# A third state buffer in a scan, and three unequal groups of columns in a mixture of experts

## What was changed

In the first stage `hb` has three buffers, taken in the order 0, 1, 2, ..., and 1 for the last state. The wait for a free buffer goes from ahead of the first multiplication to ahead of the first scan, and `finish` is split: its first block stays in the middle of state 15, its second goes behind the state. The sixteen columns of the experts' four groups become groups of 28, 24 and 12 columns (31, 27 and 15 tiles). A list covers at most 16 columns, so the first group needs two lists before the first tile. Fetches begin at a group's third tile instead of its fourth and come at up to two columns a tile; of two sums in a tile, the first one's transposes stand ahead of the tile's second matmuls. The ring of fetched columns has five places where it had three.

```diff
-        dA, hb = (sb(n, [P, 2, MB, T]) for n in ("dA", "hb"))
+        dA, hb = sb("dA", [P, 2, MB, T]), sb("hb", [P, 3, MB, T])
+        TURN_OF = [0, 1, 2] * (NS // 3) + [1]
+        BACK = [next(k for k in range(1, NS) if TURN_OF[(n - k) % NS] == TURN_OF[n]) for n in range(NS)]
@@ scan (VectorE)
-                        if not (is_first(s) and n < 2):
-                            dve.wait_ge(hhi_s, g - 1)
-                            dve.wait_ge(save_s, g - 1)
                     for m in range(HM * h, HM * h + HM):
                         ...
                         dve.tensor_tensor(bank[:, DBU + m % 2], dtu[:, b, m], bank[:, B_BANK + n % 2], ALU.mult).then_inc(dbu_s, 1)
+                    if h == 0 and not (is_first(s) and n < BACK[n]):
+                        dve.wait_ge(hhi_s, g - BACK[n] + 1)
+                        dve.wait_ge(save_s, g - BACK[n] + 1)
                     for m in range(HM * h, HM * h + HM):
                         ...
-                        dve.tensor_tensor_scan(out=hb[:, n % 2, m], data0=dA[:, n % 2, m], data1=bank[:, DBU + m % 2],
+                        dve.tensor_tensor_scan(out=hb[:, TURN_OF[n], m], data0=dA[:, n % 2, m], data1=bank[:, DBU + m % 2],
@@ step (VectorE)
                             if n == 15:
-                                finish(s - 1)
+                                finish(s - 1, (0,))
                         scan(s, b, n, 1)
+                    if not first:
+                        finish(s - 1, (1,))
@@ experts
-GROUPS_T = 4
-GROUP_N = NB // GROUPS_T
-GROUP_TILES = 2 * GROUP_N * P // SLOT + EXPERTS - 1
+GROUP_SIZES = (28, 24, 12)
+GROUPS_T = len(GROUP_SIZES)
+GROUP_AT = [sum(GROUP_SIZES[:k]) for k in range(GROUPS_T + 1)]
+GROUP_TILES = [2 * n * P // SLOT + EXPERTS - 1 for n in GROUP_SIZES]
+TILE_AT = [sum(GROUP_TILES[:k]) for k in range(GROUPS_T + 1)]
+LIST_N = 16
+LISTS = [(gr, a, min(a + LIST_N, n)) for gr, n in enumerate(GROUP_SIZES) for a in range(0, n, LIST_N)]
+FIRST_LISTS = sum(gr == 0 for gr, a, b in LISTS)
-        XG, WB, YG = 4, 3, 3
+        XG, WB, YG = 4, 3, 5
-        def fetch_of(t):
-            gr, j = divmod(t, GROUP_TILES)
-            return (gr - 1) * GROUP_N + j - 3 if gr > 0 and 3 <= j < 3 + GROUP_N else None
+        FIRST, RATE = 2, 2
+        def fetches(t):
+            gr, j = place(t)
+            n = GROUP_TILES[gr] - FIRST - 1
+            if gr == 0 or not 0 <= j - FIRST < n:
+                return range(0)
+            size, at = GROUP_SIZES[gr - 1], GROUP_AT[gr - 1]
+            spread_n = min(size, RATE * n)
+            return range(at + (j - FIRST) * spread_n // n, at + (j - FIRST + 1) * spread_n // n)
+        def sums(t):
+            return fetches(t - 1) if t > 0 else range(0)
@@ tensor
-                list_of(0)
+                for p in range(FIRST_LISTS):
+                    list_of(p)
                 ...
                     if t + 1 < NT_:
                         up(t + 1)
+                    for c in sums(t)[:-1]:
+                        back(c)
                     down(t)
-                    if sum_of(t) is not None:
-                        back(sum_of(t))
+                    for c in sums(t)[-1:]:
+                        back(c)
@@ vector
-                    if sum_of(t) is not None:
-                        weigh(sum_of(t))
+                    for c in sums(t):
+                        weigh(c)
+                    for c in sums(t)[:-1]:
+                        add_residual(c)
                     add_bias(t)
```

More of the change, by code:

```diff
@@ L564, in save @@
                     act.wait_ge(scan_s, MB * (s * NS + n + 1))
-                    act.copy(state[:, b, n, :], hb[:, n % 2, :, T - 1]).then_inc(save_s, 1)
+                    act.copy(state[:, b, n, :], hb[:, TURN_OF[n], :, T - 1]).then_inc(save_s, 1)
                 def gelus(q, f0):
@@ L691, in join, with finish @@
                     dve.tensor_tensor(y2[:], bank[:, TURN:TURN + KB], yn[:, b], ALU.add).then_inc(y2_s, 1)
-                def finish(q):
+                def finish(q, blocks):
                     dve.wait_ge(res_s, q + 1)
-                    for ob in range(KB):
+                    for ob in blocks:
                         dve.wait_ge(dn_s, KB * q + ob + 1)
@@ L729, in _ @@
                 join(LAST, 1)
-                finish(LAST)
+                finish(LAST, range(KB))
 NB = M // P
@@ L808, in __init__ @@
         self.rows = nc.dram_tensor(f"{name}_rows", (M, C), F32, kind="Internal").ap()
-        self.slots = [nc.dram_tensor(f"{name}_slots{k}", (GROUP_SLOTS, C), F32, kind="Internal").ap() for k in range(GROUPS_T)]
+        self.slots = [nc.dram_tensor(f"{name}_slots{k}", (GROUP_TILES[k] * SLOT, C), F32, kind="Internal").ap() for k in range(GROUPS_T)]
 def rows(ap, n=P):
@@ L1741, in experts_phase @@
         field_b = sb("field_b", [P, 2, CH, NB], BF16)
[L1742 removed]
+        IN, OUT, COLS = 4, LIST_N // 4, MOST * SLOT_SUB
         num_b = sb("num_b", [P, 1, P, IN], BF16)
[L1744 removed]
+        col_b = sb("col_b", [P, max(GROUP_SIZES) // IN, 1, IN], BF16)
         part_f = sb("part_f", [P, 1])
[L1746 to L1748 removed]
+        lo1, hi1 = sb("lo1", [P, CH, OUT, P, IN], BF16), sb("hi1", [P, CH, OUT, COLS, IN], BF16)
+        hi2 = sb("hi2", [P, CH, OUT, 2, COLS, IN], BF16)
+        ids_f, ids = sb("ids_f", [P, GROUPS_T, COLS]), sb("ids", [P, GROUPS_T, COLS], I32)
         w_1, w_2 = sb("w_1", [P, WB, KB, FE]), sb("w_2", [P, WB, FEB, C])
@@ L1764, in experts_phase, with place, group_of, width @@
         QUADS = NB // SUB
-        def fetch_of(t):
-            gr, j = divmod(t, GROUP_TILES)
-            return (gr - 1) * GROUP_N + j - 3 if gr > 0 and 3 <= j < 3 + GROUP_N else None
[L1771 to L1775, removed]
+        def place(t):
+            gr = sum(t >= at for at in TILE_AT[1:GROUPS_T])
+            return gr, t - TILE_AT[gr]
+        def group_of(c):
+            return sum(c >= at for at in GROUP_AT[1:GROUPS_T])
+        def width(gr):
+            return GROUP_TILES[gr] * SLOT_SUB
+        FIRST, RATE = 2, 2
[9 more added lines that the diff above has]
+            return fetches(t - 1) if t > 0 else range(0)
+        in_time = [c for t in range(NT_) for c in fetches(t)]
+        late = range(len(in_time), NB)
+        assert in_time == list(range(len(in_time)))
         with nc.Block() as block:
@@ L1803, in _ @@
                     sp.wait_ge(yo_s, t + 1)
[L1804 to L1809, removed]
+                    sp.dma_start(g.slots[place(t)[0]].rearrange("(n u p) c -> n p u c", u=SLOT_SUB, p=P)[place(t)[1]], yo[:, t % 2]).then_inc(y_stored[t % 2], 16)
+                    for c in sums(t - 1) if t > 0 else ():
+                        after_sum(c)
+                for c in sums(NT_ - 1):
+                    after_sum(c)
+                for c in late:
                     after_sum(c)
@@ L1843, in fetch @@
                 def fetch(c):
-                    done = (c // GROUP_N + 1) * GROUP_TILES
-                    if c % GROUP_N == 0:
+                    gr = group_of(c)
+                    done = TILE_AT[gr + 1]
+                    if c == GROUP_AT[gr]:
                         pool.wait_ge(y_stored[0], 16 * ((done + 1) // 2))
@@ L1860, in _ @@
                         gather(t + XG)
-                    if fetch_of(t) is not None:
-                        fetch(fetch_of(t))
-                for c in late_fetches:
+                    for c in fetches(t):
+                        fetch(c)
+                for c in late:
                     fetch(c)
@@ L1873, in places, with list_of @@
                     pe.matmul(bank[:, UP + 1, 0:NB * EXPERTS], ones[:], chosen, start=True, stop=True).then_inc(within_s, 1)
[L1875 to L1878, removed]
+                def list_of(p):
+                    gr, lo_, hi_ = LISTS[p]
+                    pe.wait_ge(one_s, CH * (p + 1))
+                    pe.wait_ge(two_s, CH * 2 * (p + 1))
+                    if gr > 0 and lo_ == 0:
                         pe.wait_ge(idf_s, gr)
-                    last = CH * GROUP_N - 1
                     for k in range(CH):
-                        for n in range(GROUP_N):
+                        for n in range(hi_ - lo_):
                             o, i = divmod(n, IN)
-                            at = k * GROUP_N + n
-                            mm = pe.matmul(bank[:, TURN, 0:2 * GROUP_COLS], lo1[:, k, o, :, i], hi2[:, k, o, :, :, i],
-                                           start=at == 0, stop=at == last)
+                            mm = pe.matmul(bank[:, TURN, 0:2 * width(gr)], lo1[:, k, o, :, i], hi2[:, k, o, :, 0:width(gr), i],
+                                           start=k == 0 and lo_ + n == 0, stop=k == CH - 1 and lo_ + n == GROUP_SIZES[gr] - 1)
                     mm.then_inc(listed, 1)
@@ L1936, in _ @@
                 for t in range(NT_):
-                    if 0 < t < GROUPS_T:
-                        list_of(t)
-                    if t == GROUPS_T:
```

(72 more changed lines are left out.)

42 lines of the change are left out of this document (21 added, 21 removed).

## The program it belongs to

```python
# first stage, for every token t
h = exp(dt * A) * h + (dt * u)[:, :, None] * B[:, None, :]     # 512 channels, 16 states
y = einsum('bdn,bn->bd', h, C)
y2 = ((y + u * D) * silu(z)) @ W_out.T + yn
y3 = gelu(y2 @ W1.T + b1) @ W2.T + b2 + y2
# experts: the two best of four for every token
topk_s, topk_i = top_k(scores, 2);  w = softmax(topk_s)
for e in range(4):
    g = where(topk_i == e, w, 0).sum(-1)
    out += g[..., None] * (gelu(x @ W1[e] + b1[e]) @ W2[e] + b2[e])
```

## The kernel as it stood

| what | value |
|---|---|
| median of three runs | 5609.29 us (5607.81 to 5609.64) |
| profiled execution | 5606.85 us, span 5605.3 us |
| granted TensorE clock, mean | 0.858 |
| busy share of the span | PE 77%, DVE 74%, POOL 60%, ACT 46% |
| first stage, 150 to 2280 us: busy | PE 1816, DVE 1913, POOL 1880, ACT 1352 us, clock 0.89 |
| expert tiles, 5100 to 5500 us: busy | PE 400, DVE 174, POOL 186, ACT 121 us, clock 1.00 |
| end, 5560 to 5605 us: busy | PE 11, DVE 20, POOL 27, ACT 0 us, clock 0.50 |

### One profiled run, no edit

How to read it: one execution, slowest core, us unless ns; L and a number is a source line. 1 busy time by engine, 2 the same in 40 slices (tenths; PEclk the granted TensorE clock), 3 DMA queues, 4 the chain that set the end, 5 groups by cost and what they waited for, 6 DMA issues and landing times. The chain is left out here.

```text
span 5605.3 us, 60284 instructions
## 1 busy us (share of the span) xinstructions
PE 4294.7 (77%) x17206; PEld 2698.7 (48%) x17206; DVE 4150.2 (74%) x7063; ACT 2585.8 (46%) x4123; POOL 3366.2 (60%) x2151
## 2 busy tenths in 40 slices
PE   6788888888888888873675799955666276669997
PEld 2233333333333333352675688843554276558885
DVE  5998989888998898679786534446987987753444
ACT  5566666666666666362443233224325154423231
POOL 4988888888888888605885244430000488623444
PEclk7898899888988898985887899977878588879998
DMA  1111111111111111063000134442205400012444
GB/s 54 42 42 39 42 42 42 42 42 38 42 42 42 42 41 35 30 183 40 5 5 9 54 97 131 129 163 80 77 37 191 54 5 5 4 48 83 130 129 138
DMA packets 222655, 349.40 MB, mean 62 GB/s; under 512 B 78576, under 2 KB 127856, under 8 KB 220048
## 3 DMA queue, kind: packets, MB, share of 16 engines
q1 hardware_dynamic: 169616, 235.33, 13.8%
q0 software_dynamic: 52736, 110.67, 7.1%
HBM read 253.57 MB, written 92.31 MB: 62 GB/s over the span
## 5 line engine op out<-in xcount | busy, mean ns | idle before, releaser
L677 DVE TENSOR_TENSOR_SCAN mamba_hb<-mamba_dA,mamba_state,mamba_bank 128x512 f32<-128x512 f32 x1024 | 1251.9, 1264 | 24.0 <-ACT mamba_dA L560 24.0
L673 DVE TENSOR_TENSOR mamba_bank<-mamba_dtu,mamba_bank 128x512 f32<-128x512 f32 x1024 | 651.9, 682 | 134.6 <-ACT mamba_state L565 65.5
L1670 PE MATMUL g_edges_near_sum<-g_edges_rhs,g_edges_lo 128*128 128x160 f32 (+11 forms) x2368 | 489.2, 367 | 329.6 <-DVE g_edges_rhs L1511 219.9
L258 POOL TENSOR_TENSOR mamba_hc_hi<-mamba_hb,mamba_c_ring 128x1024 f32<-128x1024 f32 x256 | 602.6, 2354 | 171.7 <-DVE mamba_hb L677 171.4
L560 ACT ACTIVATE mamba_dA<-mamba_dt,mamba_a_neg 128x512 f32<-128x512 f32 x1024 | 654.8, 711 | 4.1 <-POOL mamba_dt L238 3.0
L376 PE MATMUL mamba_bank<-mamba_hc_lo,mamba_ident 128*128 128x512 f32 x1024 | 595.3, 711 | 68.8 <-POOL mamba_hc_lo L254 68.8
L1839 POOL DMA_INDIRECT g_experts_xg<-g_rows,g_experts_ids x304 | 307.7, 1012 | 563.8 <-PE g_experts_bank L1896 438.4
L262 POOL TENSOR_TENSOR mamba_y_hi<-mamba_y_hi,mamba_hc_hi 128x1024 f32<-128x1024 f32 x256 | 602.0, 2351 | 20.2
L254 POOL TENSOR_TENSOR mamba_hc_lo<-mamba_hb,mamba_c_ring 128x1024 f32<-128x1024 f32 x256 | 602.1, 2352 | 17.7 <-DVE mamba_hb L677 17.7
L1670 PEld LDWEIGHTS g_edges_near_sum<-g_edges_rhs,g_edges_lo 128*128 128x128 f32 x2368 | 431.4, 228 | 352.3 <-issue 225.7
L1907 PE MATMUL g_experts_bank<-g_experts_xs,g_experts_w 128*128 128x256 f32 x2432 | 554.9, 382 | 0.0
(11 more groups left out here) (395 smaller groups left out, 7539.0 us busy)
## 6 DMA issues: line engine op xcount, KB each, us to landing
mamba_c_ring<-mamba_c_rows SPq DMA_DIRECT2D x128, 512.0 KB, 3.5
g_slots<-g_experts_yo SPq DMA_DIRECT2D x152, 256.0 KB, 2.1
g_features_xt<-x SPq DMA_DIRECT2D x32, 512.0 KB, 4.1
g_features_ends<-in_L_ffn_edge_index SPq DMA_DIRECT2D x32, 512.0 KB, 3.6
g_rows<-g_features_by_token POOLq DMA_DIRECT2D x32, 512.0 KB, 4.2
g_experts_xt<-x SPq DMA_DIRECT2D x32, 512.0 KB, 5.1
kernels_mask<-in_L_conv_mask SPq DMA_DIRECT2D x12, 768.0 KB, 8.2
mamba_xt<-in_x SPq DMA_DIRECT2D x16, 512.0 KB, 3.8
```

Source lines behind the costliest of these rows:

```text
L258: pool.tensor_tensor(hc_hi[:], hb[:, n % 2, HM:MB], c, ALU.mult).then_inc(hhi_s, 1)
L673: dve.tensor_tensor(bank[:, DBU + m % 2], dtu[:, b, m], bank[:, B_BANK + n % 2], ALU.mult).then_inc(dbu_s, 1)
L677: dve.tensor_tensor_scan(out=hb[:, n % 2, m], data0=dA[:, n % 2, m], data1=bank[:, DBU + m % 2], initial=state[:, b, n, m:m + 1], op0=ALU. ...
L1670: mm = pe.matmul(near_sum[:, j, h0 * TW:h1 * TW], lo[:, q % BUFS, j * P:(j + 1) * P], rhs[:, q % BUFS, h0:h1].rearrange("p n c -> p (n c)" ...
```

## Timing with the edit

Faster: a run takes 1.0% less time than it did.

| | before | after |
|---|---|---|
| median | 5608.81 us (5607.81 to 5609.64, 4 runs) | 5554.16 us (5548.9 to 5557.95, 4 runs) |
| ratio | | 0.9900, 95% interval 0.9888 to 0.9911 |
| profiled execution | 5606.85 us, span 5605.3 | 5550.94 us, span 5549.3 |

What follows compares the result with a forecast made beforehand. It took VectorE, busy 1913 of 2130 us, to bound the first stage and nearly gapless matmuls the experts; 60 us there plus 42 us in both expert phases made 102 us, so 5507 us, range 5465 to 5550.

Steps and rivals of the forecast that it cites:

- The third buffer: First stage, VectorE: 20 us gained of the 65.5 us wait for the saved state, 10 us of GpSimd's 17.2 us product wait.
- The last addition: First stage, VectorE: two scans moved ahead cover most of 4.3 us per last addition, 60.4 us in 14 waits; 45 us gained.
- the deduction of 15 us: First stage: 15 us taken off the 75 us gain for what PE and GpSimd give back.
- the sum: First stage: gains of 20, 45 and 10 us make 75 us, less 15 us given back: 60 us.
- The experts: Both expert phases: 21 us net gain in each, 42 us together.
- a longer head: Each expert phase: first list covers 28 columns, not 16, before any tile starts, costing about 9 us.
- 73 tiles for 76: Each expert phase: three tiles fewer, at 7.56 us with a sum and about 0.5 less without, gain 21 us.
- the columns behind the last tile and the deeper ring: Each expert phase: four of 16 late columns, 2.5 us each, move into tiles; fewer ring waits; 9 us net gain.
- A single sum: Expert tiles: a tile with a sum takes 7.56 us, one without about 0.5 us less.
- The feared stall of TensorE's queue: Both expert phases: two sums per tile stall the in-order PE queue about 4 us in each of 36 tiles.
- that rival: Experts' PE queue stalls while the first stage gives everything back: about 5640 us; chance of slower 0.02.

## Looking back

### Why the prediction was wrong in the first stage, and nearly right in the experts

The change gained 55 us where 102 were forecast. **The main cause of the outcome: the first stage gave 24 us where 60 were forecast, because most of the waits that the change removed there were waited again at other places. The third state buffer freed nothing: 79.9 us of waits went, and 35.9 us came back at the decay and 37.2 us at the spread of B. The split of the last addition removed 48.9 us of waits and was worth 22.9.** The expert stages gave 34 us where 42 were forecast, and stages that the change does not touch took 2 us more. With the split alone the first stage went from 2383.1 to 2360.2 us, with the buffer alone to 2381.5, with both to 2359.3.

*The third buffer, forecast at 30 us: wrong.* VectorE waited 65.5 us for the saved state and 17.2 us for GpSimd's product. The prediction let most of the first come back at the decay and kept 20 us of it and 10 us of the second. The step that failed is the price of what VectorE would wait for next. The decay took back 35.9 us, not more than was reckoned, but the spread of B, for which this term had nothing, took 37.2 us: the multiplication, moved ahead of the wait for a free buffer, now waited for TensorE, where the spread stands in the queue behind the feed-forward matmuls. With the buffer alone the stage was 1.6 us shorter and the kernel took 5604.0 us, not to be told from 5608.2. For the decay the reason stands in the program: ScalarE makes the save and the next decay one behind the other, and the scan needs the decay too. State 13 of the same step in both kernels, first ScalarE and then VectorE, before:

```profile
1463.33 0.20 ACT L565 COPY mamba_state<-mamba_hb 128x4 f32<-128x4 f32 x1
1463.55 1.28 ACT L560 ACT_TABLE_LOAD   x1
1464.84 2.56 ACT L560 ACTIVATE mamba_dA<-mamba_dt,mamba_a_neg 128x512 f32<-128x512 f32 x4
```

```profile
1463.75 1.29 DVE L673 TENSOR_TENSOR mamba_bank<-mamba_dtu,mamba_bank 128x512 f32<-128x512 f32 x2 [1.25 <-ACT mamba_state L565]
1465.66 2.45 DVE L677 TENSOR_TENSOR_SCAN mamba_hb<-mamba_dA,mamba_state,mamba_bank 128x512 f32<-128x512 f32 x2 [0.62 <-ACT mamba_dA L560]
```

and with the whole change:

```profile
1449.20 0.19 ACT L568 COPY mamba_state<-mamba_hb 128x4 f32<-128x4 f32 x1
1449.41 1.28 ACT L563 ACT_TABLE_LOAD   x1
1450.71 2.56 ACT L563 ACTIVATE mamba_dA<-mamba_dt,mamba_a_neg 128x512 f32<-128x512 f32 x4
```

```profile
1448.21 1.29 DVE L673 TENSOR_TENSOR mamba_bank<-mamba_dtu,mamba_bank 128x512 f32<-128x512 f32 x2 [0.54 <-PE mamba_bank L365]
1451.53 2.45 DVE L680 TENSOR_TENSOR_SCAN mamba_hb<-mamba_dA,mamba_state,mamba_bank 128x512 f32<-128x512 f32 x2 [2.03 <-ACT mamba_dA L563]
```

The scan starts 2.33 us behind the save in both (1465.66 - 1463.33 and 1451.53 - 1449.20). The multiplication now runs earlier and the scan waits longer. The page before had the sign of it: the scan waited for the decay 43 times, 24.0 us in all, nearly as often as the multiplication for the save (42 times). So a wait that is followed by a second wait for the same engine was here no slack. That a table load stands between save and decay makes it longer; the Trainium skill, page "ScalarE: Activation LUTs", section "What ACT_TABLE_LOAD costs", gives about 1283 ns for one load, and here it is 1.28 us.

*The last addition, forecast at 45 us: its wait was sized right, its worth was not.* The wait fell from 60.4 to 11.5 us, by 48.9, and the stage with the split alone by 22.9. In that run 20.5 us came back where VectorE waits for ScalarE's root, 9.4 us at GpSimd's product, and about 9 us at the jump of the loop, where a short part of the addition now stands ahead in place of two scans; the saved state was waited for about 13 us less. The step that failed is the deduction of 15 us, for both edits together, for what the other engines would give back: by the lists of VectorE's waits with the whole change, 129 us of the waits that were to shrink went and 106 us came back elsewhere, where the sum had let 83 of 143 come back. The root's wait shows how it comes back. TensorE in the changed kernel, state 2 of one step and of the step after it (the addition of a state, L379, then the variance, L312):

```profile
1354.53 1.98 PE L379 MATMUL mamba_bank<-mamba_hc_lo,mamba_ident 128*128 128x512 f32 x4 [0.40 <-POOL mamba_hc_lo L257]
1356.35 1.88 PE L312 MATMUL mamba_bank<-mamba_xm,mamba_ones_mean 128*128 128x512 f32 x4
...
```

```profile
1495.64 3.78 PE L379 MATMUL mamba_bank<-mamba_hc_lo,mamba_ident 128*128 128x512 f32 x4 [4.01 <-POOL mamba_hc_lo L257]
1499.21 3.07 PE L312 MATMUL mamba_bank<-mamba_xm,mamba_ones_mean 128*128 128x512 f32 x4
```

After 0.40 us of idle time the eight matmuls ran at a granted clock of 1.00 (2.4 GHz) and took 3.70 us from begin to end; in the next step, after 4.01 us of waiting for GpSimd, the same eight took 6.64 us at a granted clock of 0.55, nearly all of it at 1.2 GHz. The Trainium skill, page "TensorE: Matmul & The Clock Gate", section "HAM oscillation — how this bites in real kernels", describes a kernel whose matmul groups start slow again after each wait for data; the trace agrees for the wait of 4.01 us. In the second step VectorE waits 3.50 us for the root behind them, in the first not at all. Counted from each step's begin, the eight started 2.6 us later in the second step, since GpSimd's product came later, and lasted 2.9 us longer; both are in the wait. When matmuls of zeros filled some of TensorE's idle time in the changed kernel, its clock rose from 0.90 to 0.94 and the stage shrank by 24.4 us, to 2334.9. That is what a higher clock gave back there. It does not show that the clock took back what the split freed: the granted clock of the stage was no lower with the change than before (0.90 and 0.89), and the kernel before was not run with its idle time filled.

*What else was tried as the cause.* With 2.2 us less of GpSimd's work in each step, or with 1.3 us less of ScalarE's, the stage stayed at 2359.8 and 2360.2 us, against 2359.3; with the variance matmuls moved ahead in TensorE's queue it was 2366.5, with VectorE's loop written out 2355.3. The two reliefs, which both leave a part of the computation out, and the written-out loop together went well below, to 2323.3 us. So none of these alone sets the stage: what is taken away in one place is waited again at the next. In the run with less GpSimd work TensorE's same matmuls took 34 us longer, at a clock of 0.88; in the run with less ScalarE work the clock stayed at 0.90, and 17.0 us less at the decay became 16.3 us more at the spread of B.

*A regularity that stays open.* In the changed kernel, and with the split alone, most pairs of steps last 283.0 to 283.5 us, and with less GpSimd or ScalarE work again so; with TensorE's idle time filled most last 279.4 to 280.1, and with the two reliefs and the written-out loop together first about 279.9 and then 276.5. Before the change they wander between 283.8 and 287.8. These lengths lie 3.4 us apart, so a relief seems to pay only when it brings the step to the next one. But with the loop alone written out, and with the variance matmuls moved ahead, the pairs wander too, between 280.0 and 286.0 us. That falls of the clock hold the steps where they are held is argued from this and from the filled run and is not shown; why the stage keeps its pace stays open.

*The experts, forecast at 42 us: 34 us measured (15.9 and 18.3).* The terms for the second stage: a longer head, +10.3 us where 9 were forecast; 73 tiles for 76, with more sums in them, -18.0 where -21 and +2 were; the columns behind the last tile and the deeper ring, -10.6 where -11 were. A single sum costs a tile 0.21 us and not 0.5, a second one 0.63 us. The feared stall of TensorE's queue, 4 us in each of 36 tiles with two sums, did not come: there are 32 such tiles, and most take 8.1 to 8.4 us, against 7.56 with one sum. (By its own terms that rival would have ended at about 5711 us and not at 5640: 36 times 4 us more, 42 us less.) Each of the three terms came within 2 us, with some luck in the second, where the costs of a first and a second sum missed in opposite directions.

### What to carry to other kernels

Before a wait is counted as gain, read what the same engine waits for next, on every engine that feeds it: here another buffer took away 79.9 us of waits and the next two producers gave 73.1 us of them back. In a loop where TensorE, VectorE and GpSimd are each busy for 0.85 to 0.91 of the time, as here, a wait taken away on one can be mostly waited again elsewhere; of the two edits one was worth about half of the wait that it took away, and the other next to nothing. An experiment with each edit by itself says more than the list of waits. Where TensorE's clock falls behind its waits, as after the 4.01 us here, it can pay to fill them: 24.4 us in this stage.

### What the runs showed of the hardware

Extra matmuls shortened a stage: 1050 more in 2120 us, 24.4 us less time, clock 0.94 for 0.90. A VectorE addition of 512 columns with both inputs in SBUF took 1.94 us in the mean beside a busy GpSimd, where the multiplication of 512 columns with one input in PSUM takes 0.68 us. The Trainium skill, page "SBUF — State Buffer", section "SBUF: two separate sides", says that a VectorE instruction with two SBUF inputs and a GpSimd one that reads SBUF shut each other out of a shared port; the 1.94 us fit that, and no run here shows the same addition beside an idle GpSimd. The jump of VectorE's loop left it idle for 2.5 to 2.7 us a round with the last part of the addition (0.74 us) ahead of it, for 1.1 to 1.3 us with two scans (2.45 us) ahead of it, and with the loop written out the wait for the spread of B there was at most 0.23 us.
